# Local attention: the second tile of the projected q and k copied by VectorE in place of ScalarE

### What does this kernel compute?

```python
def _layer(x, wqkv, qs, ksc, wo, lg, lb, w1, b1, w2, b2):
    h = shift_token(x)
    q, k, v = jnp.split(h @ wqkv, 3, axis=-1)      # 3 x 512 columns
    q, k, v = (to_heads(q), to_heads(k), to_heads(v))   # 8 heads of 64
    q = l2norm(q) * qs
    k = l2norm(k) * ksc
    q, k = rotary_xpos(q, k)
    o = local_attention(q, k, v)                   # window 64
    x = x + o.transpose(0, 2, 1, 3).reshape(b, n, INNER) @ wo
    ...                                            # feed-forward
    return x
...
x = x + _layernorm(_L0_attn_ref(_layernorm(x), ...))   # Nystrom attention
x = x + _layernorm(_L0_ffn_ref(_layernorm(x), ...))    # two of _layer
x = x + _layernorm(_L1_attn_ref(_layernorm(x), ...))   # causal attention
x = x + _layernorm(_L1_ffn_ref(_layernorm(x), ...))    # experts
```

### Which lines change?

In local attention ScalarE copies only tile 0 of the projected q and k. Tile 1 is copied by VectorE with `tensor_copy`, in the same step of the lane as ScalarE's copy (for k ahead of the sums of q's squares). Whoever waited for the copy of tile 1 (the next projection, ScalarE's squares, GpSimd's first rotary multiply) waits for VectorE's signal instead.

```diff
             def projected(kind, name):
                 for i in range(TPS):
                     if kind:
-                        pe.wait_ge(*at(f"act.{'qk'[kind - 1]}{i}"))
+                        pe.wait_ge(*at(f"{('act', 'dve')[i]}.{'qk'[kind - 1]}{i}"))
...
             def copied(rows, name):
-                for i in range(TPS):
-                    act.wait_ge(*at(f"pe.{name}{i}"))
-                    act.activation(rows[:, i, :], psum[:, 2 * lane + i, :], ACT.Copy).then_inc(*did(f"act.{name}{i}"))
+                act.wait_ge(*at(f"pe.{name}0"))
+                act.activation(rows[:, 0, :], psum[:, 2 * lane, :], ACT.Copy).then_inc(*did(f"act.{name}0"))
 
             def squared(rows, name):
                 for i in range(TPS):
-                    act.wait_ge(*at(f"act.{name}{i}"))
+                    act.wait_ge(*at(f"{('act', 'dve')[i]}.{name}{i}"))
...
+            def copied(rows, name):
+                dve.wait_ge(*at(f"pe.{name}1"))
+                dve.tensor_copy(rows[:, 1, :], b1).then_inc(*did(f"dve.{name}1"))
+
...
-            yield
-            yield
+            copied(x_q, "q")
+            yield
+            yield
+            copied(x_k, "k")
             summed("q")
...
             def sined(rows, kind, name):
                 for i in range(TPS):
...
-                    pool.wait_ge(*at(f"act.{name}{i}"))
+                    pool.wait_ge(*at(f"{('act', 'dve')[i]}.{name}{i}"))
```

### What did one profiled run look like?

How to read it: one execution, slowest core, us unless ns; L and a number is a source line. 1 busy time by engine, 2 the same in 40 slices (tenths; PEclk the granted TensorE clock), 3 DMA queues, 4 the chain that set the end, 5 groups by cost and what they waited for, 6 DMA issues and landing times.

```text
span 3055.9 us, 57368 instructions
## 1 busy us (share of the span) xinstructions
PE 2705.0 (89%) x21315; PEld 2168.4 (71%) x21315; DVE 2037.2 (67%) x6381; ACT 1936.7 (63%) x4598; POOL 1267.0 (41%) x1316
## 2 busy tenths in 40 slices
PE   5998999999999999998899868998779988699986
PEld 3667888888888888886677645776447765477754
DVE  5886776777676767777656567565685655866555
ACT  4764545555555554555687767777767877678684
POOL 2433444444444434446663118541075610558100
PEclk9999999999999999999899989999889999799996
DMA  5551110100101100000000000000000000000000
GB/s 169 189 203 40 32 33 26 32 29 29 32 25 32 33 28 29 29 22 1 1 1 1 1 8 8 1 1 1 5 11 1 1 1 2 11 5 1 1 2 8
DMA packets 72152, 82.88 MB, mean 27 GB/s; under 512 B 6976, under 2 KB 54208, under 8 KB 71872
## 3 DMA queue, kind: packets, MB, share of 16 engines
q1 hardware_dynamic: 71872, 79.20, 8.0%
HBM read 43.53 MB, written 35.65 MB: 26 GB/s over the span
## 4 chain that ended last, share of the span: by engine, by line
PE 61%; ACT 15%; DVE 13%; issue 2%; POOL 2%; POOLq 0%; DVEq 0%
PE psum L518 10%; PE psum L523 10%; PE psum L882 4%; PE psum L936 3%; ACT work L1012 3%; PE psum L1275 3%; PE psum L1165 2%; ACT work L1318 2%; PE psum L1284 2%; PE psum L490 2%; ACT work L1323 2%; PE psum L919 2%; PE psum L951 2%; PE psum L498 2%; PE psum L928 2%
## 5 line engine op out<-in xcount | busy, mean ns | idle before, releaser
L743 POOL TENSOR_TENSOR work<-work 128x544 f32<-128x544 f32 (+1 forms) x384 | 444.0, 1160 | 651.2 <-DVE work L674 606.8
L518 PE MATMUL psum<-work 128*128 128x136 f32 x3072 | 422.0, 282 | 24.6 <-DVE work L680 23.9
L523 PE MATMUL psum<-work 128*128 128x136 f32 x3072 | 431.8, 285 | 7.7 <-DVE work L674 7.7
L523 PEld LDWEIGHTS psum<-work 128*128 128x128 f32 x3072 | 381.0, 190 | 52.8 <-issue 38.3
L518 PEld LDWEIGHTS psum<-work 128*128 128x128 f32 x3072 | 381.6, 190 | 42.8 <-DVE work L680 32.3
L613 ACT ACTIVATE work<-work 128x544 f32<-128x544 f32 (+1 forms) x320 | 184.8, 589 | 333.5 <-DVE work L680 333.5
L674 DVE SCALAR_TENSOR_TENSOR work<-work,psum 128x544 f32<-128x544 f32 x384 | 276.0, 719 | 110.4 <-PE psum L518 108.6
L680 DVE SCALAR_TENSOR_TENSOR work<-psum,work 128x544 f32<-128x544 f32 x320 | 229.9, 722 | 131.2 <-PE psum L523 93.8
L852 DVE CUSTOM_DVE_ANT_0 work<-psum,c_bias 128x128 f32<-128x128 f32 (+1 forms) x512 | 151.9, 354 | 136.5 <-PE psum L1275 136.4
L882 PE MATMUL psum<-b_wqkv,feat 128*128 128x512 f32 x384 | 197.2, 638 | 46.7 <-ACT work L967 35.9
L1012 ACT ACTIVATE work<-work,small 128x128 f32<-128x128 f32 (+1 forms) x512 | 222.1, 511 | 19.3 <-DVE small L1065 18.8
(11 more groups left out here) (252 smaller groups left out, 6260.3 us busy)
## 6 DMA issues: line engine op xcount, KB each, us to landing
k_turn<-gram SPq DMA_DIRECT2D x64, 256.0 KB, 2.9
k_turn<-kern SPq DMA_DIRECT2D x64, 256.0 KB, 3.1
kern<-work SPq DMA_DIRECT2D x32, 256.0 KB, 2.5
gram<-work SPq DMA_DIRECT2D x32, 256.0 KB, 2.8
kern<-q_turn SPq DMA_DIRECT2D x32, 256.0 KB, 2.4
gram<-k_turn SPq DMA_DIRECT2D x32, 256.0 KB, 2.8
stream<-in_x SPq DMA_DIRECT2D x4, 512.0 KB, 6.3
x<-in_x SPq DMA_DIRECT2D x16, 128.0 KB, 2.4
```

Source lines behind the costliest of these rows:

```text
L518: mm = pe.matmul(out_of(j), st[:, j, 0:P], st[:, j, :], start=True, stop=True)
L523: mm = pe.matmul(out_of(j), diff[:, j, 0:P], diff[:, j, :], start=True, stop=True)
L743: pool.tensor_tensor(lin[:, :, columns], part[:, :, columns], diff[:, :, columns], ALU.subtract).then_inc(*did("pool.lin"))
```

### How fast was the old version?

| what | before |
|---|---|
| median of 3 runs (lowest, highest) | 3058.26 us (3048.97, 3064.11) |
| profiled execution, its span | 3057.25 us, 3055.9 us |
| TensorE matmul busy | 2705.0 us (89%) |
| VectorE busy | 2037.2 us (67%) |
| ScalarE busy | 1936.7 us (63%) |
| GpSimd busy | 1267.0 us (41%) |
| chain that ended last, by engine | PE 61%, ACT 15%, DVE 13% |
| projections (L882): busy, idle before, of it for the ScalarE copies (L967) | 197.2 us, 46.7 us, 35.9 us |
| mean granted TensorE clock | 0.947 |

### What was expected?

It took TensorE to bound local attention, with ScalarE second and VectorE third. A gain of 13 us from an earlier ScalarE, less 4 us on VectorE, gave about 3,049 us; it predicted 3,048 us, range 3,022 to 3,070.

### Did it help?

The kernel now needs 0.61% more time.

The change made the kernel slower: 3074.90 us (six runs, 3072.39 to 3075.76) against 3061.19 us for the kernel before (six runs, 3048.97 to 3067.76). The ratio is 1.0061 with a 95% interval of 1.0039 to 1.0082, so some 19 us (the two medians lie 13.7 us apart). The profiled execution has a span of 3071.5 us and a granted clock of 0.941 (before: 3055.9 us, 0.947).

The account below looks back on a forecast made before the run.

Parts of the forecast that it names:

- Who bounds the stage: In local attention, roughly 1,419 to 2,815 us, TensorE is busiest and ends most of the chain; ScalarE second, VectorE third.
- The amount moved: In local attention 64 copies of 0.60 us (38 us) leave ScalarE; 64 of about 0.68 us (44 us) join VectorE.
- No direct wait becomes shorter at the k projection: The k projection begins behind another lane's matmuls; its first tile waits only for the copy that stays on ScalarE.
- A gain of 9 us, and a few more, from an earlier ScalarE: ScalarE reaches another lane's exponentials 0.6 us earlier: some 9 us over local attention, a few more where ScalarE is behind.
- VectorE gives back about 4 us: VectorE waits for the second projection and copies before other lanes' peaks and sums, on the chain perhaps one time in ten.
- The way to the other side: VectorE's new waits hold up peaks and normalisations TensorE needs: half of 44 us on the chain, less 9 us, gives 3,071 us.

### Why was the prediction wrong?

It said 3,048 us, no measurable change or a small gain; measured were 3,074.9, with a ratio of 1.0061 (1.0039 to 1.0082) to the kernel before. Below, the late part is the time from the end of the first four sequences' local attention to the last store, 1366.2 us before and 1382.5 us with the change.

**The main cause.** The change has VectorE, which works in order, wait for the q projection of the second tile ahead of the work of the lanes that follow in the round. Where another lane's experts run beside local attention, their chain of small VectorE operations, and copies and norms that TensorE and ScalarE need, stand behind that wait. With the wait alone put into the kernel before, and no copy moved, the kernel took 3074.4 us, 0.90% (0.67 to 1.14) slower, and the late part took 1382.5 us, as with the whole change. With the same copies on the same engines, but q's put behind the other lanes' work of its round, the kernel took 3049.6 us, as long as the one before (ratio 0.9997). The loss lies in the three overlaps of local attention with the experts, 22.3 us: TensorE stood there 15.2 us longer, and its matmuls, the same ones, took 6.9 us longer at a lower granted clock (0.86, where it was 0.87 to 0.89).

**What GpSimd adds.** In each overlap one experts' chain slides under GpSimd's long rotary operations, beside which two-input operations of VectorE take up to 1.2 us in place of 0.17: it grew from 4.14 to 6.99 us in the first overlap and by 1.7 us in the other two, while another chain became 1.1 us shorter. With GpSimd's q operations cut to almost nothing in both kernels, this chain took 3.2 us behind the same wait, and the 16.3 us between the late parts became -0.2 us. But that is a sum of two things: the three overlaps with the experts still lost 13.4 us, and the stretches between them gained 13.7. TensorE was idle in the late part for 5.1 us more than in its partner, where it is 10.8 us more when GpSimd has all of its work. So contention is a part of the cause, by these two kernels at most 9 of the 22 us lost in the overlaps. The rest stays with the wait and the lower clock that goes with it; which of them brought the other was not tried.

**Who bounds the stage.** That TensorE is busiest and ScalarE second inside local attention was right, and the three stretches of it without the experts lost nothing (they were 5.9 us shorter, within their own spread). But the whole stage was judged by stretches of that kind. There VectorE holds 19.5 of 520 us of the chain that ended last; in the three overlaps with the experts, before the change, it holds 155 of 681 us, and they lost 22.3 us.

**The amount moved.** 38 us off ScalarE and 44 us onto VectorE were forecast; busy time changed by -27.8 and +41.5 us. Each copy takes 0.68 us on VectorE, as forecast. ScalarE's copies take 0.60 us by their records, but the records of two in a row overlap, 0.98 us for a pair, so the sum of 38 us was too large.

**No direct wait becomes shorter at the k projection.** Right: it still starts behind other work, after both copies.

**A gain of 9 us, and a few more, from an earlier ScalarE.** The copies did leave the chain that ended last: they held 16.4 us of it before and 1.8 us after. The few us more did not come: TensorE's idle time before the projections that ended with a ScalarE copy was 39.7 us, where it was 35.9. With k's copy alone moved the kernel took 3039.0 us, 0.34% (0.19 to 0.50) faster, and the late part was 13.3 us shorter. This is near the 9 us and a few, but partly by luck: TensorE's idle time fell by only 2.2 us there, and its matmuls took 11.2 us less, a matter of the granted clock, which the prediction did not have. For q the gain did not come: even with the wait out of the way the kernel took 10.6 us longer than with q left on ScalarE.

**VectorE gives back about 4 us.** This is the step that failed. It took the new load as 44 us of copies, one in ten on the chain, and gave the wait no price of its own. The load was harmless for k, whose copies never waited. The wait was 36.7 us in 29 places, all before copies of q, and its price went with what stood behind it in VectorE's queue and with what GpSimd did when that at last ran. In place of 4 us, q's copy alone on VectorE cost some 40 us (3090.0 us, ratio 1.0145), and the wait without any copy some 25. The view of the line after the change:

```profile
L1033 DVE COPY work<-psum x64: 674/684/693, 1422.6 to 2832.8; 128x512 f32<-128x512 f32 x64
its engine sat idle before it (us, times) until:
  PE psum L882: 36.7, 29
```

**The way to the other side** was named as new waits on VectorE, with 3,071 us, close to what came and of the right kind. But it was to hold up peaks and normalisations for which TensorE waits, and its size was half of the copies' 44 us, not a price of the wait; that the number came close is luck. What stood behind the wait was the experts' chain, and behind that the copy of the turned k and a norm, for which TensorE and ScalarE waited (5.41 and 6.72 us in the overlap shown).

The contention fits the rule of the Trainium skill, SBUF — State Buffer, section "Who interferes with whom": a VectorE instruction with two inputs in SBUF contends with a GpSimd instruction that reads SBUF, while a tensor_reduce never does. The trace agrees: beside the same GpSimd operations the two-input ones took 0.98 to 1.19 us and the reductions between them 0.17 us. By the same section a tensor_scalar can contend too; line 791 is one, and its pair took 1.45 us in place of 0.60 beside GpSimd, in this case also with GpSimd's shorter sine multiplies.

### What carries over to other kernels?

When work is moved to another engine, price its wait apart from its work: look up when its input is ready and what stands behind it in that engine's order. The k copy, ready when VectorE came to it, was worth 10 us; the q copy, which was not, cost 40 us alone, and with q's copy put later in the same round the two together cost nothing against the kernel before. Then look at each overlap of stages by itself, since a look at one stretch hid the others, where the receiving engine held far more of the chain, and look at what the delayed work will now run beside. And when a difference of some us is to be explained, split it into TensorE's idle and busy time first: here the busy time of the same matmuls differed by up to 31 us between kernels, with the granted clock.

### What did the runs show that was not expected?

- Small VectorE operations on 128x16 elements took 0.17 us alone and up to 1.28 us beside GpSimd's 128x512 operations, which take 1.27 us each.
- A wait put in by itself, with no copy moved, was as costly as the whole change (late part 1382.5 us in both).
- The two halves of one change pulled opposite ways: -13.3 us for k and +34.3 us for q in the late part.
- Identical kernels differed by more than 10 us in the whole time, and these times go with the granted clock: the kernel before took 3038.3 us at 0.954 and 3063.9 us at 0.945. Among the profiles the late part began between 1684.1 and 1702.3 us though the change acts on little of what lies ahead of it; why wasn't tried.
